# Adapters' A as columns of the last stage's weight, and weight blocks loaded earlier

**Profiler page.** The page is one execution under the profiler, slowest core; times in us unless marked ns, Lnnn a source line. Parts: engine busy times, 40 slices in busy tenths (PEclk is TensorE's granted clock), DMA queues, the critical chain, the costliest instruction groups (busy, mean ns, idle before and its releaser), DMA issues.

```text
span 1679.1 us, 34381 instructions
## 1 busy us (share of the span) xinstructions
PE 1619.1 (96%) x11930; PEld 1429.3 (85%) x11930; DVE 1060.7 (63%) x1810; ACT 565.1 (34%) x989; POOL 388.0 (23%) x266
## 2 busy tenths in 40 slices
PE   7999899998999999999999999999999999999998
PEld 6999799996777777777777777878889999999998
DVE  6878688884988898896777776733333332334332
ACT  5676577772111111113554544411111211111100
POOL 0020213132221331252333332412222221111110
PEclk9999899999999999999999999999999999999999
DMA  8886877663344444436566654465555546434351
GB/s 283 253 282 217 187 228 232 224 216 95 100 125 116 112 111 125 121 92 126 126 128 120 121 118 101 103 188 172 156 163 117 129 104 120 107 101 121 88 122 52
DMA packets 477699, 243.51 MB, mean 145 GB/s; under 512 B 397340, under 2 KB 413724, under 8 KB 477092
## 3 DMA queue, kind: packets, MB, share of 16 engines
q1 hardware_dynamic: 477604, 242.22, 54.9%
HBM read 178.95 MB, written 63.20 MB: 144 GB/s over the span
## 4 chain that ended last, share of the span: by engine, by line
PE 82%; SPq 7%; DMA 5%; DVE 3%; issue 2%; ACT 2%; POOL 0%; ACTq 0%; DVEq 0%
PE acc L822 49%; PE acc L680 13%; PE wps L822 7%; SPq L383 3%; PE xps L659 2%; PE xps L919 2%; PE xps L752 2%; PE xps L807 2%; DMA x_in<-in_x 2%; DMA w_raw<-in_L_attn_w_out 1%; PE xps L796 1%; DMA cT_d<-cT_sb 1%; SPq L451 1%; PE wps L659 1%; SPq L377 1%
## 5 line engine op out<-in xcount | busy, mean ns | idle before, releaser
L822 PE MATMUL acc<-w_hi,act_hi 128*128 128x512 f32 (+1 forms) x1280 | 498.8, 390 | 14.0 <-DVE nat L1290 9.3
L822 PE MATMUL acc<-w_lo,act_hi 128*128 128x512 f32 (+1 forms) x1280 | 490.2, 383 | 0.0
L822 PE MATMUL acc<-w_hi,act_lo 128*128 128x512 f32 (+1 forms) x1280 | 490.2, 383 | 0.0
L1471 POOL TENSOR_TENSOR act_lo<-act_raw,act_hi 128x1024 fp32r<-128x1024 f32 x91 | 230.2, 2530 | 725.4 <-ACT act_hi L1010 725.4
L680 PE MATMUL acc<-wc,x_st 128*128 x2048 | 308.1, 297 | 1.7 <-DVE wc L1151 1.1
L822 PEld LDWEIGHTS acc<-w_hi,act_hi 128*128 128x128 f32 x1280 | 241.8, 189 | 69.9 <-DVE nat L1290 11.9
L822 PEld LDWEIGHTS acc<-w_hi,act_lo 128*128 128x128 f32 x1280 | 241.6, 189 | 46.4
L822 PEld LDWEIGHTS acc<-w_lo,act_hi 128*128 128x128 f32 x1280 | 242.2, 189 | 44.0
L680 PEld LDWEIGHTS acc<-wc,x_st 128*128 128x128 f32 x2048 | 268.6, 190 | 8.1 <-issue 4.1
L1465 POOL TENSOR_TENSOR c_sum<-c_sum,c_part 128x256 f32<-128x256 f32 x64 | 66.7, 1043 | 317.4 <-DVE c_sum L1180 317.4
L1010 ACT ACTIVATE act_hi<-act_raw 128x1024 fp32r<-128x1024 f32 x92 | 97.0, 1054 | 114.3 <-PE wps L896 67.0
(11 more groups left out here) (153 smaller groups left out, 2374.4 us busy)
## 6 DMA issues: line engine op xcount, KB each, us to landing
wc_raw<-in_L_cond_weight SPq DMA_DIRECT2D x128, 256.0 KB, 4.4
x_tr<-xT_d SPq DMA_DIRECT2D x96, 256.0 KB, 3.5
act_raw<-cT_d SPq DMA_DIRECT2D x48, 512.0 KB, 4.2
gl_st<-g_d SPq DMA_DIRECT2D x64, 136.5 KB, 2.7
x_in<-in_x SPq DMA_DIRECT2D x32, 256.0 KB, 4.5
xT_d<-x_tr SPq DMA_DIRECT2D x32, 256.0 KB, 4.2
cT_d<-cT_sb SPq DMA_DIRECT2D x64, 128.0 KB, 3.7
w_raw<-in_L_attn_w_qkv SPq DMA_DIRECT2D x64, 128.0 KB
```

Source lines behind the costliest of these rows:

```text
L822: last = nc.tensor.matmul(dst, a[:, u, k, :], w[:, k, cols], start=(k == 0 and n == 0), stop=(close and k == KC - 1 and n == 2))
L1471: nc.gpsimd.tensor_tensor(act_lo[:, u, :, :], act_raw[:, u, :, :], act_hi[:, u, :, :].bitcast(F32), ALU.subtract).then_inc(act_lo_ready[u], 1)
```

**Old kernel.**

| what | value |
|---|---|
| median of 3 runs | 1682.18 us (1679.61 to 1683.71) |
| profiled execution | 1680.87 us, span 1679.1 us |
| TensorE matmul busy | 1619.1 us, 96% |
| VectorE busy | 1060.7 us, 63% |
| ScalarE busy | 565.1 us, 34% |
| GpSimd busy | 388.0 us, 23% |
| share of the chain that ended last | PE 82%, SPq 7%, DMA 5%, DVE 3% |
| mean granted TensorE clock | 0.990 of full speed |

**Task.**

```python
# x: 32 sequences x 64 tokens x 1024, float32
c   = einsum('bsi,boi->bso', x, cond_weight[expert_ids])        # one of 8 weights per sequence
q, k, v = split(clip(c @ w_qkv.T, -8, 8))                       # 3 x 1024 columns
q, k = layer_norm(q), layer_norm(k)
x   = x + causal_alibi_attention(q, k, v, heads=32) @ w_out.T
h   = x @ base_weight.T + base_bias                             # with an adapter of rank 16 per sequence:
h   = h + (x @ lora_A[lora_ids].T) @ lora_B[lora_ids].T
ffn = h @ W.T + b                                               # one rank of 8, 16, 32, 64 per token
ffn = ffn + mask_by_best_gate(h @ A.T) @ B.T                    # gate = argmax(softmax(h @ gate_w.T + gate_b))
out = x + ffn
```

**Modification.** In the last stage's weight, 32 columns are put ahead of the 1092: the two adapters' A of the tile at hand, renewed for each tile. The first column part then has 396 columns, and its first 32 are `u` for all tokens and both adapters. VectorE masks them by token, splits them into four parts of 32 columns, and TensorE turns these once inside the second part's products; ScalarE copies the result to `u_st`. A is loaded by 32x32 squares (eight transfers instead of two) and turned and split by VectorE and ScalarE. The addition of the adapter rows to the first part moves behind the second part's products, and the gates, which read that part, start then; the gated rows are turned inside the third part's products. The first block of K's weight is loaded before Q starts and turned after the first clipping; the output projection's blocks are loaded one pair of tiles ahead. Some of the masks of attention are built earlier, and a few buffers share memory.

```diff
+        def last_cols(c):
+            return slice(0, R2 + FCH) if c == 0 else slice(R2 + c * FCH, R2 + (c + 1) * FCH)
+        def last_part(c, first=0, end=FCH):
+            off = R2 if c == 0 else 0
+            return acc3[c][:, off + first:off + end]
...
 # transfers
+                if i == STEPS - NT:
+                    load_w(K, 0)
...
-                if p == F and not (isinstance(t, int) and t < 2):
-                    sp.wait_ge(u_done, t - 1)
...
                 for s, n in enumerate(adapters):
-                    sp.dma_start(la_raw[s * RANK:(s + 1) * RANK, :],
-                                 lora_a[bass.ds(n, 1), :, :].rearrange("a r i -> (a r) i")).then_inc(la_loaded[s], 16)
+                    squares = lora_a[bass.ds(n, 1), :, :].rearrange("a r (k b j) -> b (a r) k j", b=NB, j=SQ)
+                    for b in range(NB):
+                        sp.dma_start(la_sq[b * SQ + s * RANK:b * SQ + (s + 1) * RANK, :, :], squares[b, :, :, :]).then_inc(la_loaded[s], 16)
...
                 if p == V:
                     if isinstance(t, int) and t == 0:
+                        load_w(O, 0)
...
             def prep(p, b):
-                load_w(p + 1, b)
+                if p == V:
+                    if not (isinstance(b, int) and b >= KC - 1):
+                        load_w(O, b + 1)
+                elif not (p == Q and isinstance(b, int) and b == 0):
+                    load_w(p + 1, b)
...
 # TensorE
-            def turn_a(t):
-                for k in range(KC):
-                    last = nc.tensor.transpose(xps[0][:, k * R2:(k + 1) * R2], la_raw[:, k * P:(k + 1) * P], ident[0:R2, 0:R2])
-                last.then_inc(la_turned, 1)
-            def lora_u(t, u):
...
-                for k in range(KC):
-                    last = nc.tensor.matmul(xps[1][0:R2, 0:P], la_T[:, k, :], act_raw[:, u, k, :],
-                                            start=(k == 0), stop=(k == KC - 1))
-                last.then_inc(u_done, 1)
+            def turn_u(t, step):
+                if step == 6:
+                    pe.wait_ge(u_split, t + 1)
+                    nc.tensor.transpose(wps[1][:, P:2 * P], u_parts[:, :, :].rearrange("p a r -> p (a r)"), ident[:, :]).then_inc(uT_done, 1)
+            def turn_gated(t, step):
+                if step == 10:
+                    pe.wait_ge(a_ready, 2 * t + 2)
+                    nc.tensor.transpose(wps[1][:, 0:P], a_parts[:, :, :].rearrange("p a r -> p (a r)"), ident[:, :]).then_inc(aT_done, 1)
...
             def main_last(t, i, u):
+                pe.wait_ge(la_lo_ready, t + 1)
+                def add_rows(c):
+                    return nc.tensor.matmul(last_part(c), u_st[:, :], gl_st[:, 1 - u, c * FCH:(c + 1) * FCH],
+                                            start=False, stop=True, skip_group_check=True)
                 for c in range(3):
-                    products(F, u, c, acc3[c][:, 0:FCH], slice(c * FCH, (c + 1) * FCH), True)
+                    cols = last_cols(c)
+                    between = partial((nothing, turn_u, turn_gated)[c], t)
+                    last = products(F, u, c, acc3[c][:, 0:cols.stop - cols.start], cols, True, between)
                     if c == 0:
+                        last.then_inc(u_done, 1)
+                    if c == 1:
                         pe.wait_ge(u_ready, t + 1)
                         pe.wait_ge(gl_loaded[u], 64 * (i + 1))
-                        if not (isinstance(t, int) and t == NT - 1):
-                            lora_a_in(t + 1)
-                    last = nc.tensor.matmul(acc3[c][:, 0:FCH], u_st[:, :], gl_st[:, 1 - u, c * FCH:(c + 1) * FCH],
-                                            start=False, stop=True, skip_group_check=True)
-                    if c == 0:
-                        last.then_inc(ag_done, 1)
-                        if not (isinstance(t, int) and t == NT - 1):
-                            turn_a(t + 1)
-                    if c == 1:
-                        pe.wait_ge(a_ready, 2 * t + 2)
-                        nc.tensor.transpose(wps[1][:, 0:P], a_parts[:, :, :].rearrange("p a r -> p (a r)"), ident[:, :]).then_inc(aT_done, 1)
+                        add_rows(0).then_inc(ag_done, 1)
+                    if c:
+                        add_rows(c)
...
-                if not (isinstance(t, int) and t == NT - 1):
-                    pe.wait_ge(act_loaded[1 - u], acts_in(F, i + u, 1 - u))
-                    lora_u(t + 1, 1 - u)
...
 # ScalarE
+            def split_a(t):
+                act.wait_ge(la_ready, t + 1)
+                if not (isinstance(t, int) and t == 0):
+                    act.wait_ge(u_done, t)
+                nc.scalar.activation(w_hi[F][:, :, 0:R2], la_T[:, :, :], ACT.Copy).then_inc(la_hi_ready, 1)
+            def copy_u(t, i, u):
+                act.wait_ge(uT_done, t + 1)
...
+                nc.scalar.activation(u_st[:, :], wps[1][:, P:2 * P], ACT.Copy).then_inc(u_ready, 1)
...
 # VectorE, phases Q and K
-                if p in (Q, K) and isinstance(t, int) and t == 0:
-                    turn_w(p + 1, 0)
...
                         nc.vector.tensor_scalar(nat[:, u, c * 512:(c + 1) * 512], acc[c][:, :], CLIP, -CLIP, ALU.min, ALU.max).then_inc(acc_free[c], 1)
...
+                    if isinstance(t, int) and t == 0:
+                        turn_w(p + 1, 0)
...
 # VectorE, last stage
+            def turn_a(t):
+                for w in range(2):
+                    dve.wait_ge(la_loaded[w], 16 * NB * (t + 1))
...
+                nc.vector.transpose(la_T[:, :, :].rearrange("p k r -> p (k r)"), la_sq[:, :, :].rearrange("p k j -> p (k j)")).then_inc(la_ready, 1)
+            def split_a(t):
+                dve.wait_ge(la_hi_ready, t + 1)
+                nc.vector.tensor_tensor(w_lo[F][:, :, 0:R2], la_T[:, :, :], w_hi[F][:, :, 0:R2].bitcast(F32), ALU.subtract).then_inc(la_lo_ready, 1)
-            def split_u(t, i, u):
+            def split_u(t):
                 dve.wait_ge(u_done, t + 1)
+                nc.vector.tensor_tensor(u_nat[:, :], acc[0][:, 0:R2], u_mask[:, :], ALU.mult).then_inc(u_masked, 1)
...
+                twice = u_nat[:, :].unsqueeze(1).to_broadcast([P, 2, R2])
+                nc.vector.tensor_copy(u_parts[:, 0:2, :].bitcast(F32R), twice).then_inc(u_step, 1)
...
+                nc.vector.tensor_tensor(u_parts[:, 2:4, :].bitcast(F32R), twice, u_parts[:, 0:2, :], ALU.subtract).then_inc(u_split, 1)
             def main_last(t, i, u):
+                split_u(t)
+                if not (isinstance(t, int) and t == NT - 1):
+                    turn_a(t + 1)
                 gates(t)
+                if not (isinstance(t, int) and t == NT - 1):
+                    split_a(t + 1)
...
-                if not (isinstance(t, int) and t == NT - 1):
-                    split_u(t + 1, i + u, 1 - u)
```

**Forecast.** TensorE was taken to set the pace where the change acts. The sum was 1682 - 27 - 14 - 8 = 1633 us, and some clock given back made 1631 us likeliest, range 1617 to 1648 us.

**After the run.** Faster: a run takes 3.4% less time than it did.

The changed kernel took 1624.32 us (median of 4 runs, 1621.11 to 1631.67) against 1682.95 us of the kernel before measured beside it: a ratio of 0.9661 with a 95% interval of 0.9623 to 0.9698, 3.4% faster.

A forecast was written before the change was run, and what follows sets the result against it.

The forecast's parts named there:

- the last stage: Last stage: 2.8 us per token tile removed, less added work and returning waits, net 1.7 us; 27 us over 16 tiles.
- the output projection's weight: Value phase: TensorE's seven waits, 13.4 us, go when blocks load ahead, with some weight-load idle; about 14 us.
- K's first block: First query tile: a wait up to 6.2 us for clipping behind a transfer goes, plus lower-clock microseconds; about 8 us.
- the clock: After the first value tile: some clock given back moves the likeliest time from 1633 to 1631 us.
- a product which stands bare on the chain gives back its whole time: Last stage, per tile: A product 1.86 us and A's turning 0.61 us go, with 0.1 to 0.2 us detours; 2.8 us.
- The 32 more columns: Last stage, per tile: 32 columns added to 24 products that take 4.19 us at 364 columns; costs 0.37 us.
- the turn of `u`: Last stage, per tile: one more 128x128 turn on TensorE, costing about 0.15 us.
- The two waits that come back: Last stage, per tile: next tile waits 0.3 us for its bank; gated values' turn and copy, too little hidden, another 0.3.
- the gates still came in time: Last stage: gates start after the second column part, end 2.9 us later; the turn comes some 3.7 us after, so they fit.
- the step that all of it goes: First query tile: the clipping wait goes entirely, with the lower-clock microseconds behind the gap, about 8 us.
- The way to a slower kernel: Last stage: A's eight transfers per tile hold up VectorE, over 3 us more each; with late loads 1690 us; slower 0.03.

**Why the prediction was right, and where its terms were off.**

**The outcome.** The forecast was 1631 us (1617 to 1648), faster with a chance of 0.95; measured were 1624.3 against 1683.0 us, 59 us less where 51 were forecast. The main cause is TensorE's queue, which sets the end: the last stage's tile lost 2.04 us of matmuls net, 32.7 us in 16 tiles, and the waits for late weight blocks went, with the slow clock behind them 20.3 us in the value phase and 4.6 us in Q and K. These sum to 57.6 of the 59.8 us between the profiled spans. The causes were also taken apart: with the output projection's transfers alone put back the kernel took 1647.0 us, with K's first block alone put back 1627.3 us (too close to the changed kernel's 1621.1 to 1631.7 us for the time to tell; the trace shows 4.6 us), and with both put back 1646.2 us, where the last stage kept its whole gain (374.3 us from the first combined product to the last bank, 407.0 before). That the total came this near owes something to luck: 27 us were forecast for the last stage, 14 for the output projection's weight, 8 for K's first block and 2 for the clock, and the third was 3.4 us too high where the others were 10 us too low together.

**The last stage, forecast 27 us, measured 32.7.** The step that a product which stands bare on the chain gives back its whole time held: the product with A and the turning of A cost 2.06 and 0.81 us, 2.87 together, forecast 2.8. With seven eighths of the A product left out of the kernel before, a tile took 1.30 us less, where the product's row had fallen by 1.52 us; the difference went to the addition that needs `u`, which then had to wait for it. The 32 more columns cost 0.35 (forecast 0.37), the turn of `u` 0.12 (0.15). The two waits that come back, for the bank that the output addition empties and for ScalarE's copy of the turned gated values, were forecast at 0.3 us each and were 0.18 and 0.22 us. They were sized too high, which is most of why 1.7 us a tile was forecast and 2.04 measured. That the second is a wait for the copy was shown by turning the gated values four products sooner: 0.21 us a tile went, 3.1 us over 15 tiles, and the gates still came in time, as forecast.

**The output projection's weight, forecast 14 us and 2 us of clock, measured 20.3.** The step was mis-sized: I took the sum of TensorE's listed waits, 13.4 us, and gave the lower clock 2 us, after the first value tile. Two of the seven waits were followed by a stretch at the lower clock. The timeline of the kernel before, and its windows (busy us by engine, granted clock, DMA):

```profile
773.42 1.09 PE L727 MATMUL wps<-ident,w_raw 128*128 128x128 f32 x8 [2.34 <-DMA w_raw<-in_L_attn_w_out]
774.45 2.94 PE L796 MATMUL xps<-aux 32*64 32x64 f32 x128
...
1031.97 1.97 PE L727 MATMUL wps<-ident,w_raw 128*128 128x128 f32 x8 [3.41 <-DMA w_raw<-in_L_attn_w_out]
```

```profile
1030.00:1040.00 10.00, 7.96 (x123) 6.62 (x126) 1.39 (x2) 2.92 (x6) 0.00 (x0) 0.66 0.13 20
```

The eight turnings took 1.97 us where they take 1.09 behind the shorter waits, and the clock was 0.66 on average, that is 1.2 GHz for most of the stretch and 2.4 GHz in the rest. Counted by the durations, the slow stretch behind this wait cost about 3 us. The one behind the first wait cost about as much: the score products took 2.94 in place of 2.01 us, and ten products of 512 columns started 0.43 in place of 0.23 us apart. Waits of 13.4 us and 6 us of slow clock make 19.4 of the 20.3 us. The waits are the part that comes back each time, the clock less so: with these transfers put back alone they cost 17.9 us, 15.3 of them waits, with a slow stretch behind one wait only. In the Trainium skill, "TensorE: Matmul & The Clock Gate", Part 1, the gate's default is the lower rate and TensorE's activity releases the higher one. That the granted clock fell here at idle stretches of 2.34 and 3.41 us agrees.

**K's first block, forecast 8 us, measured 4.6 over Q and K.** The removed cost was sized rightly: a wait of 6.15 us and a stretch at a clock of 0.52 (404 to 410 us) behind it. TensorE's wait in the kernel before:

```profile
404.51 0.79 PE L822 MATMUL acc<-w_hi,act_hi 128*128 128x512 f32 x1 [6.15 <-DVE nat L1290]
```

and in the changed one, one tile of Q later and at K's start:

```profile
411.81 0.50 PE L825 MATMUL acc<-w_hi,act_hi 128*128 128x512 f32 x1 [2.33 <-DVE nat L1293]
...
594.97 0.80 PE L825 MATMUL acc<-w_hi,act_hi 128*128 128x512 f32 x1 [1.97 <-DVE nat L1293]
```

What failed is the step that all of it goes. VectorE was busy 18.8 of the 20 us from 400 to 420 in the changed kernel, so most of the same work came due a tile later, and TensorE waited 2.33 us at 411.8 us; K's start then took waits of 0.20 and 1.97 us with a clock of 0.62 behind them (594 to 598 us), where one of 1.22 us had been, at the full clock. Putting the block back as before gave a wait of 6.6 us again and cost 4.6 us in all. Some of the missing gain is chance of the clock: with only the gated values turned sooner, Q and K being the same code, the same wait at K's start was followed by the full clock,

```profile
597.17 0.50 PE L825 MATMUL acc<-w_hi,act_hi 128*128 128x512 f32 x1 [1.97 <-DVE nat L1293]
```

and Q and K took 379.8 in place of 381.6 us, which makes the gain 6.4 us. K's start waited 1.22 us in the kernel before, 2.19 us with its order of loading and turning but the new masks, 2.40 us with its masks but the new order, and 2.17 us with both new. So either change by itself goes with a wait about 1 us longer, and the two do not add up; why is not settled.

**The way to a slower kernel** that the forecast named, that A's finely cut transfers would hold up VectorE ahead of the gates and cost over 3 us a tile, did not come. TensorE had no wait for A or for the gates in the last stage, and VectorE's last step of the gates (the low part of the gated values) ended at 1540.57 us, 0.8 us before the turn's weight load at 1541.41.

**What to carry to other kernels.**

When TensorE is the chain, price a removed product by the start-to-start time around it and not by its row: the detour through another kind of matmul cost 2.06 us where the row said 1.86. A wait for a late transfer costs its own length and what the clock loses behind it, which was 0 to about 3 us a wait here, so give the slow stretch a range in the sum. Where the engine that releases the wait is nearly full (VectorE was busy 18.8 of 20 us here), expect part of the wait to turn up again one tile later. A small product can ride as extra columns of a large one for 15 ns per product of 32 columns, if its result is wanted a whole part later, which hides the chain of small steps behind it.

**What the runs showed of the hardware.**

- The clock did not fall by the length of the wait alone. With the output projection's transfers put back, a wait of 2.27 us at 988.5 us was followed by turnings of 1.65 us in place of 1.09, while one of 3.33 us at 1031.5 us was followed by 1.09 us, at the full clock; in the kernel before, 3.41 us at 1032 us was followed by 1.97 us. The same 1.97 us wait at K's start was followed by a granted clock of 0.62 (594 to 598 us) in the changed kernel and by the full clock (597 to 601 us) in the one with the gated values turned sooner, whose code there is the same.
- A 32x128 operation of VectorE that takes 0.28 us took 2.36 us beside GpSimd's 2.42 us subtraction. An engine off the chain can stretch a short step of it eightfold.
- The start-up stretch, untouched by any of these edits, ended between 385.6 and 389.7 us in the profiled runs. These 4 us are as large as some of the effects looked for, so they were read from stretches cut at the same instructions rather than from whole times.
